# Degree sums from ScalarE's pick pass, a gather moved from TensorE to GpSimd, and a reordered seam in a two-step graph network kernel

## The chip, the cores and the metric

The kernel runs on one core of a Trainium2 chip. Its time is the device time of one execution in microseconds (us); the figure given is the median of three timed runs. A core has five engines that run their own instruction streams and meet through semaphores: TensorE (PE, matrix products; its weight loads are shown as PEld), VectorE (DVE), ScalarE (ACT), GpSimd (POOL) and SyncE (SP), which here only issues transfers. Sixteen DMA engines move data between DRAM and the on-chip memories.

## The reference

A graph with N = 3125 nodes and E = 53125 edges, sorted by destination; 128 channels per node, 32 features per edge. Two rounds of message passing share their weights:

```python
h = relu(layernorm(x))
for _ in range(2):
    m_ij = relu(concat(h[src], h[dst], edge_attr) @ We1 + be1) @ We2 + be2
    h = h + segment_sum(m_ij, dst, N)
out = x + h + bias
```

All is float32.

## The kernel before, in words

**Folding.** We1 is split by rows: `p = h @ We1[src part]` and `q = h @ We1[dst part]` are tables with one row a node, kept in DRAM (`p_tab`, `q_tab`). The pre-activation of an edge is `p[src] + q[dst] + edge_attr @ We1[edge part] + be1`. We2 comes after the sum over edges: the kernel sums relu'd rows per node into `msgT` and multiplies by We2 a tile of 128 nodes at a time. be2 counts once per edge, so each node's number of edges (its degree) is needed: `deg_one`, row 0, collected during step 0 only and used in both steps. Between the steps the tables are updated with products of `msgT` and the folded weights `w21` and of `deg_one` and `be21`.

**Groups.** Edges go in 104 groups of 512 (four tiles of 128). As edges are sorted, the destinations of a group lie in a window of 64 nodes. One iteration is four groups, u = 0 to 3, with buffers for each u; 26 iterations make a step (`STEPS = 2`, called step 0 and step 1). Per group and step:

- SP (`load_group`, `load_window`) loads indices, destination numbers, edge features and the window's q rows, each as soon as the buffer of four groups earlier is free, in one fixed order.
- GpSimd (`windowed_group`, L341) gathers `p[src]` with one indirect DMA per tile of 128 edges. It waits for VectorE's add (`sum_done`) of four groups earlier.
- ScalarE (`build_picks`, L441 and L444) makes a 64 x 512 matrix with a one where an edge's destination is a window node: |node - dst|, then relu(1 - that). Later it applies the relu to the pre-activations (`relu_group`, L448).
- TensorE (`pre_activation`, L595) multiplies picks, edge features and ones by the q window, We1's edge part and be1.
- VectorE (L871) adds the gathered p rows; L857 builds the 128 x 64 one-hot matrices of the message sum.
- TensorE (`sum_messages`, L625) adds up the messages by window node, four float32 products. In step 0 four more products (L631), of a column of ones with the one-hot's upper halves read as bf16, count the edges of each window node.
- VectorE (`add_messages`, L883 in step 0 and L885) adds both results into `deg_one` and `msgT`.

TensorE sums a group's messages two groups after its pre-activation.

**Fetched tiles.** In u = 1 and u = 3 (`PE_GROUPS`) the fourth tile is not gathered by GpSimd: TensorE fetches it. It lays the source numbers over the array (`spread_ids`, L613), VectorE compares them with all node numbers (`build_src_onehot`, L841), TensorE multiplies the one-hots by p in three bf16 parts, 25 products of 384 columns for one tile (`fetch_rows`, L605: 12 in the slot of an even u, 13 in that of the odd one), and VectorE joins the parts (`join_rows`, L848). So GpSimd issues 14 gathers an iteration. Only in the first iteration of step 0 it issues all 16.

**Node tiles.** From iteration 3 on, one finished tile of 128 nodes is updated per iteration (`update_tiles`, L657/L658 in step 0 and L661/L662 in step 1; `finish_tiles` on VectorE; `send_tiles` on ScalarE). The last two tiles come behind the last group: in step 0 with eight products (L647/L648), two adds (L900) and stores of the p and the q rows, which step 1's gathers wait for; in step 1 with four products (L661/L662), one add (L921) and one store to `out`.

**Order.** Each engine's order is written out by hand; loops (`Fori`) repeat one iteration, the first and last ones stand outside on some engines. The seam is the stretch between the last iteration of step 0 and the first of step 1. There VectorE builds the first two one-hots of step 1 (`build_src_onehot(s + 1, 0, ...)`) in front of the last add, and ScalarE two picks.

## Time and profile before

| | us |
|---|---|
| median of three runs | 977.73 |
| lowest, highest | 974.59, 978.33 |
| the profiled execution's own time | 976.25 |
| its span, first to last instruction | 974.3 |

| engine | busy us | share of the span |
|---|---|---|
| PE | 916.2 | 94% |
| PEld | 711.0 | 73% |
| POOL | 706.4 | 72% |
| DVE | 569.7 | 58% |
| ACT | 436.5 | 45% |

The mean granted TensorE clock is 0.966 of full speed. The profile describes one execution. Busy counts neither waits nor the issue of DMAs. POOL's busy time is almost all gathers: 730 of 945 ns. A matmul's record starts when it starts to read and its end is modelled, so products in a row overlap in the records: the distance between starts is what one costs. Float32 products are recorded as two passes each.

### The profile page before, as it was taken

The page shows a single profiled execution, that of the slowest core. Times are in us where ns is not written, and L with a number is a line of the kernel's source. Part 1 is how long each engine was busy: PE and PEld are TensorE (multiplying, and loading weights), DVE is VectorE, ACT ScalarE, POOL GpSimd, SP SyncE. Part 2 cuts the span into 40 slices and gives each one's busy share as a digit, 9 for nine tenths or more (in the row PEclk, how much of TensorE's full clock was granted, in tenths as well). Part 3 has the DMA queues.
Part 4 walks back from the last instruction along what each step waited for, and adds up shares of the span by engine and source line. Part 5 has one row for each costly group of instructions (what it writes and reads, how often), then busy time and mean ns, then how long its engine had stood idle before and what let it go on. Part 6 is the DMA issues. An engine that isn't in the chain of part 4 may idle for free.

```text
span 974.3 us, 25720 instructions
## 1 busy us (share of the span) xinstructions
PE 916.2 (94%) x6738; PEld 711.0 (73%) x6738; DVE 569.7 (58%) x1281; ACT 436.5 (45%) x785; POOL 706.4 (72%) x755
## 2 busy tenths in 40 slices
PE   5499999999999999999989889999999999999997
PEld 5377777777777777777757768777777777777775
DVE  7466566566666665666644555565655656556553
ACT  4644444454354444543523445354443544445442
POOL 6677777777777777767717777777777777777773
PEclk9689999999999999999979999999999999999998
DMA  6533444344443444433413344443434333343331
GB/s 193 139 103 108 113 114 112 110 116 112 107 119 109 115 110 109 116 109 108 114 41 104 104 111 107 109 115 103 115 104 112 110 108 112 106 109 108 111 111 46
DMA packets 118484, 106.76 MB, mean 110 GB/s; under 512 B 53654, under 2 KB 86812, under 8 KB 118460
## 3 DMA queue, kind: packets, MB, share of 16 engines
q1 hardware_dynamic: 82492, 52.75, 19.0%
q0 software_dynamic: 23360, 47.89, 18.7%
q10 hardware_dynamic: 12608, 5.84, 2.1%
q8 instruction: 11, 0.18, 0.1%
q14 instruction: 13, 0.11, 0.0%
HBM read 98.18 MB, written 8.19 MB: 109 GB/s over the span
## 4 chain that ended last, share of the span: by engine, by line
PE 52%; DMA 23%; issue 9%; POOL 8%; DVE 4%; SPq 1%; ACT 1%; DVEq 1%; POOLq 0%; ACTq 0%
PE bank L605 24%; DMA gath<-p_tab,src_idx 16%; PE bank L595 10%; PE bank L625 10%; DMA src_idx<-src_groups 8%; POOL gath L341 8%; PE bank L631 2%; PE bank L657 1%; PE bank L658 1%; PE bank L546 1%; DVE act_in L871 1%; PE bank L613 1%; SPq L247 0%; DVEq L876 0%; DVE rest L822 0%
## 5 line engine op out<-in xcount | busy, mean ns | idle before, releaser
L341 POOL DMA_INDIRECT gath<-p_tab,src_idx x730 | 690.1, 945 | 253.1 <-issue 198.9
L448 ACT ACTIVATE act_in<-act_in 128x512 f32<-128x512 f32 x208 | 129.9, 624 | 276.4 <-DVE act_in L871 268.9
L605 PE MATMUL bank<-p_parts,src_onehot 128*128 128x384 bf16 x1275 | 228.5, 331 | 6.2 <-DVE gath L848 3.3
L595 PEld LDWEIGHTS bank<-rhs,lhs 97*128 97x128 f32 x1664 | 216.9, 195 | 23.6 <-issue 9.5
L595 PE MATMUL bank<-rhs,lhs 97*128 97x128 f32 x1664 | 223.8, 278 | 8.8 <-DVE act_in L871 8.7
L605 PE MATMUL bank<-p_parts,hT 128*128 128x384 bf16 x1275 | 230.2, 332 | 1.5 <-DVE gath L848 1.3
L871 DVE TENSOR_TENSOR act_in<-bank,gath 128x512 f32<-128x512 f32 x208 | 142.4, 684 | 148.1 <-DMA gath<-p_tab,src_idx 106.3
L625 PE MATMUL bank<-onehot,act_in 128*128 128x64 f32 x1664 | 212.0, 271 | 4.2 <-issue 3.7
L625 PEld LDWEIGHTS bank<-onehot,act_in 128*128 128x128 f32 x1664 | 205.6, 194 | 4.6 <-issue 4.5
L441 ACT ACTIVATE lhs<-dst_rows,window_neg 64x512 f32<-64x512 int32 x208 | 147.6, 709 | 87.6 <-DVE tile_out L921 70.0
L605 PEld LDWEIGHTS bank<-p_parts,src_onehot 128*128 128x128 bf16 x1275 | 120.9, 100 | 83.6 <-issue 6.5
L605 PEld LDWEIGHTS bank<-p_parts,hT 128*128 128x128 bf16 x1275 | 121.2, 100 | 77.4 <-issue 6.3
L444 ACT ACTIVATE lhs<-lhs 64x512 f32<-64x512 f32 x208 | 131.0, 630 | 6.6
L841 DVE TENSOR_TENSOR src_onehot<-bank,node_ids 128x1536 bf16<-128x1536 bf16 x102 | 100.8, 988 | 53.4 <-PE bank L613 43.3
L841 DVE TENSOR_TENSOR hT<-bank,node_ids 128x1536 bf16<-128x1536 bf16 x102 | 99.8, 978 | 0.0
L857 DVE TENSOR_TENSOR onehot<-rel,bank 128x256 f32<-128x256 f32 x208 | 84.8, 407 | 15.8 <-ACT deg_one L430 15.8
L848 DVE TENSOR_REDUCE gath<-bank 128x128 f32<-128x384 f32 x102 | 56.4, 553 | 52.7 <-PE bank L605 51.9
L885 DVE TENSOR_TENSOR msgT<-msgT,bank 128x64 f32 x208 | 43.8, 211 | 56.7 <-PE bank L625 33.8
L469 ACT ACTIVATE p_parts<-tile_out 128x128 f32 (+1 forms) x23 | 7.1, 310 | 137.7 <-DVE tile_out L908 132.1
L883 DVE TENSOR_TENSOR deg_one<-deg_one,bank 1x64 f32 x104 | 21.2, 204 | 48.4 <-DVE gath L848 40.5
L631 PE MATMUL bank<-onehot,ones 128*1 128x64 bf16 x416 | 29.2, 192 | 0.0
L661 PE MATMUL bank<-w,msg_tile 128*128 128x128 f32 x46 | 11.0, 321 | 18.1 <-ACT msg_tile L455 13.8
(87 smaller groups left out, 307.4 us busy)
## 6 DMA issues: line engine op xcount, KB each, us to landing
dst_rows<-dst_row SPq DMA_DIRECT2D x208, 128.0 KB
lhs<-edge_t SPq DMA_DIRECT2D x208, 64.0 KB
gath<-p_tab,src_idx POOLq DMA_INDIRECT x730
rhs<-q_tab SPq DMA_DIRECT2D x208, 32.0 KB
src_idx<-src_groups SPq DMA_DIRECT2D x208, 2.0 KB
p_tab<-base_tab SPq DMA_DIRECT2D x6, 256.0 KB, 2.5
q_tab<-base_tab SPq DMA_DIRECT2D x6, 256.0 KB, 2.4
p_tab<-tile_out ACTq DMA_DIRECT2D x23, 64.0 KB
```

Source lines behind the costliest of these rows:

```text
L341: nc.gpsimd.indirect_dma_start(gath[:, u, j, :], None, p_tab[s], bass.IndirectOffsetOnAxis(ap=src_idx[:, u, j:j + 1], axis=0)).then_inc(ga ...
L441: nc.scalar.activation(picks, dst_rows[:, u, :], ACT.Abs, bias=window_neg[:, bass.ds(k, 1)]).then_inc(dst_far_ready, 1)
L444: nc.scalar.activation(picks, picks, ACT.Relu, bias=1.0, scale=-1.0).then_inc(picks_built, 1)
L448: nc.scalar.activation(act_in[:, u, :, :], act_in[:, u, :, :], ACT.Relu).then_inc(relu_done, 1)
L595: last = nc.tensor.matmul(bank[PRE_BANK[u]][:, j * C:(j + 1) * C], lhs[:, u, j * P:(j + 1) * P], rhs[:, u, :], start=True, stop=True)
L605: last = nc.tensor.matmul(fetched, src_onehots[u // SPREAD][:, t, :], p_parts[s][:, t, :, :].rearrange("p k c -> p (k c)"), start=(t == 0) ...
L625: last = nc.tensor.matmul(m[:, 0:WINDOW], act_in[:, u, j, :], onehot[:, u, j, :], start=(j == 0), stop=(j == TILES - 1))
L631: last = nc.tensor.matmul(m[0:1, WINDOW:2 * WINDOW], ones[:, :].bitcast(bf16)[:, 1:2], half, start=(j == 0), stop=(j == TILES - 1))
L841: nc.vector.tensor_tensor(src_onehots[u // SPREAD][:, t0:t1, :], src_ids[u // SPREAD].unsqueeze(1).to_broadcast([P, t1 - t0, P]), node_ids ...
L848: nc.vector.tensor_reduce(gath[:, PE_GROUPS[f], TILES - 1, :], fetched.rearrange("p (k c) -> p c k", k=PARTS), AX.X, ALU.add).then_inc(row ...
L857: nc.vector.tensor_tensor(onehot[:, u, :, :], rel[:, bass.ds(k, 1), :].rearrange("p g j -> p (g j)").unsqueeze(2) .to_broadcast([P, TILES, ...
L871: nc.vector.tensor_tensor(act_in[:, u, :, :].rearrange("p j c -> p (j c)"), bank[PRE_BANK[u]][:, :], gath[:, u, :, :].rearrange("p j c -> ...
```

## The change

It has these parts:

1. **Degrees.** In step 0 ScalarE's second pick pass also sums its output along the 512 edges (`accum_out`) into a column `deg_cols[:, u]` of 64 window nodes. TensorE turns it into a row with one float32 product with the identity, in place of the four bf16 products. As the column is reused every four groups, the pass waits for `msgs_summed` of four groups earlier, from iteration 1 on.
2. **Last fetched tile of step 0.** In step 0's last iteration GpSimd gathers the fourth tile of u = 3 (and of u = 2 as always), 15 gathers; TensorE does no fetch there for u = 2 and 3, VectorE no one-hots and no join for it; both raise the semaphores by hand. `rows_before` counts the extra gather.
3. **Seam order.** TensorE lays out the ids for step 1 ahead of the last message sum and not in the last iteration. VectorE does the last add (`add_gathered`) first, then the message adds; its one-hot for u = 0 of step 1 comes behind the last message add and ahead of the table adds, the one for u = 1 behind the split of the last tiles. ScalarE's second pick of step 1 comes behind the stores of the last tiles.
4. **End.** In step 1 the degree products of the last two tiles start two accumulations (banks 6 and 0) ahead of the last message sum; the message products finish them behind it. VectorE prepares the residual ahead of the last message add, and adds and ScalarE stores each tile on its own.
5. **Start.** SP issues the loads of groups 2 and 3 behind the stores of the p table, ahead of those of the q table.

The last iteration is written out behind the loop on GpSimd and TensorE, too.

```diff
 # sync
-            for u in range(U):
+            for u in range(2):
                 load_group(0, 0, u, True)
...
             for b, (t0, n) in enumerate(BATCHES):
+                if b == 0:
+                    for u in range(2, U):
+                        load_group(0, 0, u, True)
                 sp.wait_ge(q_staged, b + 1)
...
 # gpsimd
-                for j in range(TILES if first and s == 0 else by_dma[u]):
+                for j in range(TILES if whole else by_dma[u]):
...
-                        windowed_group(s, 0, u, s == 0)
-                    with pool.Fori(1, ITERS) as i:
+                        windowed_group(s, 0, u, s == 0, whole=s == 0)
+                    with pool.Fori(1, ITERS - 1) as i:
                         for u in range(U):
                             windowed_group(s, i, u, False)
+                    for u in range(U):
+                        windowed_group(s, ITERS - 1, u, False, whole=s < STEPS - 1 and u >= SPREAD)
...
 # scalar
-                nc.scalar.activation(picks, picks, ACT.Relu, bias=1.0, scale=-1.0).then_inc(picks_built, 1)
+                if s == 0 and not first:
+                    act.wait_ge(msgs_summed, done - U + 1)
+                nc.scalar.activation(picks, picks, ACT.Relu, bias=1.0, scale=-1.0,
+                                     accum_out=deg_cols[:, u:u + 1] if s == 0 else None).then_inc(picks_built, 1)
...
+            def send_tail(s):
+
+                for j, staged in enumerate(((tail_p_staged, s + 1), (tile_staged, s * TURNS + LOOP_TILES + 1))):
+                    act.wait_ge(*staged)
+                    act.dma_start(out[(LOOP_TILES + j) * P:(LOOP_TILES + j + 1) * P, :], tail_out[:, j, 0, :]
+                                  ).then_inc(stored, 16)
...
 # tensor
                 if s == 0:
-                    for j in range(TILES):
-
-                        half = onehot[:, u, j, :].bitcast(bf16).rearrange("p (n two) -> p n two", two=2)[:, :, 1]
-                        last = nc.tensor.matmul(m[0:1, WINDOW:2 * WINDOW],
-                                                ones[:, :].bitcast(bf16)[:, 1:2], half,
-                                                start=(j == 0), stop=(j == TILES - 1))
+                    last = nc.tensor.matmul(m[0:1, WINDOW:2 * WINDOW], deg_cols[:, u:u + 1], ident[0:WINDOW, 0:WINDOW],
+                                            start=True, stop=True)
...
+            def start_tail(s):
+
+                pe.wait_ge(tile_staged, s * TURNS + LOOP_TILES)
+                for j in range(TAIL_TILES):
+                    nodes = slice((LOOP_TILES + j) * P, (LOOP_TILES + j + 1) * P)
+                    nc.tensor.matmul(tail_bank[j][:, 0:C], deg_one[:, nodes], tail_rows[:, :], start=True, stop=False)
+
+            def finish_tail(s):
+
+                for j, done in enumerate((tail_p_prod, tile_prod)):
+                    nodes = slice((LOOP_TILES + j) * P, (LOOP_TILES + j + 1) * P)
+                    nc.tensor.matmul(tail_bank[j][:, 0:C], msgT[:, nodes], w2[:, :], start=False, stop=True).then_inc(done, 1)
...
-                    if not first or (s > 0 and u >= SPREAD):
+                    if closing and s < STEPS - 1 and u >= SPREAD:
+                        if u == SPREAD:
+                            pe.wait_ge(rows_joined, FETCHES * (s * ITERS + i) + 1)
+                            pe.sem_inc(rows_fetched, U - SPREAD)
+                    elif not first or (s > 0 and u >= SPREAD):
                         fetch_rows(s, i, u)
...
-                    with pe.Fori(LAG + 1, ITERS) as i:
+                    with pe.Fori(LAG + 1, ITERS - 1) as i:
                         windowed_iteration(s, i, False, True)
-                    for k in (GROUPS - 2, GROUPS - 1):
-                        sum_messages(s, s * GROUPS + k, k % U, False)
+                    windowed_iteration(s, ITERS - 1, False, True, closing=True)
+                    sum_messages(s, s * GROUPS + GROUPS - 2, (GROUPS - 2) % U, False)
+                    if s < STEPS - 1:
+                        pe.wait_ge(src_onehot_ready, U * ITERS)
+                        spread_ids(ITERS)
+                    else:
+                        start_tail(s)
+                    sum_messages(s, s * GROUPS + GROUPS - 1, (GROUPS - 1) % U, False)
...
 # vector
+                        for u in range(1, SPREAD):
+                            build_src_onehot(s, 0, u)
...
                     windowed_iteration(s, ITERS - 1, False, True, last=True)
+                    add_gathered(s, s * GROUPS + GROUPS - 1, rows_before(s, ITERS, U - 1), U - 1, False)
                     add_messages(s, bases[0], (s + 1) * GROUPS - 3, (GROUPS - 3) % U, False)
-                    if s < STEPS - 1:
-                        for u in range(1, SPREAD):
-                            build_src_onehot(s + 1, 0, u)
-                    add_gathered(s, s * GROUPS + GROUPS - 1, rows_before(s, ITERS, U - 1), U - 1, False)
                     add_messages(s, bases[1], (s + 1) * GROUPS - 2, (GROUPS - 2) % U, False)
                     if s < STEPS - 1:
                         split_tiles(s, LOOP_TILES - 1)
+                    else:
+                        keep_tail(s)
                     add_messages(s, bases[2], (s + 1) * GROUPS - 1, (GROUPS - 1) % U, False)
-                    finish_tiles(s, LOOP_TILES, n=TAIL_TILES)
+                    if s < STEPS - 1:
+                        build_src_onehot(s + 1, 0, 0)
+                    if s < STEPS - 1:
+                        finish_tiles(s, LOOP_TILES, n=TAIL_TILES)
+                    else:
+                        finish_tail(s)
```

## Rows read from the trace of the kernel before

**Rows 1.** The page's part 4: the chain that ended last, by engine.

```profile
PE 52%; DMA 23%; issue 9%; POOL 8%; DVE 4%; SPq 1%; ACT 1%; DVEq 1%; POOLq 0%; ACTq 0%
```

**Rows 2.** Two windows: busy time by engine, granted clock, DMA share, GB/s.

```profile
302.00:478.80 176.80, 176.80 (x1362) 135.14 (x1361) 110.50 (x261) 79.75 (x150) 132.31 (x140) 1.00 0.41 112
700.00:874.70 174.70, 165.85 (x1213) 130.25 (x1211) 100.29 (x200) 80.77 (x140) 132.01 (x141) 0.99 0.40 109
```

**Rows 3.** Timeline of GpSimd: start, length, instruction, idle time and releaser.

```profile
47.24 0.95 POOL L341 DMA_INDIRECT gath<-p_tab,src_idx  x1 [1.33 <-DVE act_in L871]
...
431.60 0.94 POOL L341 DMA_INDIRECT gath<-p_tab,src_idx  x1 [2.07 <-issue]
...
485.66 0.95 POOL L341 DMA_INDIRECT gath<-p_tab,src_idx  x1 [0.31 <-issue]
...
508.01 0.94 POOL L341 DMA_INDIRECT gath<-p_tab,src_idx  x1 [21.41 <-DMA p_tab<-tail_out]
...
961.44 0.94 POOL L341 DMA_INDIRECT gath<-p_tab,src_idx  x1 [0.30 <-issue]
```

**Rows 4.** Timeline of step 0: one group, the next fetches, and a relu.

```profile
326.13 1.00 PE L625 MATMUL bank<-onehot,act_in 128*128 128x64 f32 x8
327.06 0.28 PE L631 MATMUL bank<-onehot,ones 128*1 128x64 bf16 x4
327.27 2.12 PE L605 MATMUL bank<-p_parts,hT 128*128 128x384 bf16 x12
329.15 0.63 ACT L448 ACTIVATE act_in<-act_in 128x512 f32<-128x512 f32 x1 [3.23 <-DVE act_in L871]
329.23 1.06 PE L595 MATMUL bank<-rhs,lhs 97*128 97x128 f32 x8
332.65 2.28 PE L605 MATMUL bank<-p_parts,hT 128*128 128x384 bf16 x13
```

**Rows 5.** Timeline of TensorE in step 1, message sum and next fetch.

```profile
525.64 1.00 PE L625 MATMUL bank<-onehot,act_in 128*128 128x64 f32 x8
526.48 2.11 PE L605 MATMUL bank<-p_parts,src_onehot 128*128 128x384 bf16 x12
```

**Rows 6.** Forms of two lines: durations min/median/max in ns.

```profile
L631 PE MATMUL bank<-onehot,ones x416: 189/190/242, 50.1 to 501.1; 128*1 128x64 bf16 x139
...
L582 PE MATMUL bank<-ones,extremes x2: 163/164/165, 21.3 to 21.3; 128*1 128x1 f32 x2
```

**Rows 7.** Timeline of TensorE in step 1: a degree product, then transposes.

```profile
957.49 0.48 PE L662 MATMUL bank<-tail_rows,deg_tile 2*128 2x128 f32 x2
957.91 0.28 PE L613 MATMUL bank<-ident,fetch_ids 128*128 128x128 bf16 x2
```

**Rows 8.** Timeline of the seam between the steps.

```profile
491.71 2.28 PE L605 MATMUL bank<-p_parts,hT 128*128 128x384 bf16 x13
495.91 1.08 PE L625 MATMUL bank<-onehot,act_in 128*128 128x64 f32 x8
499.08 1.94 PE L625 MATMUL bank<-onehot,act_in 128*128 128x64 f32 x8 [1.88 <-issue]
501.85 0.80 PE L647 MATMUL bank<-w,msgT 128*128 128x128 f32 x2 [0.53 <-DVE msgT L885]
504.85 0.42 DVE L900 TENSOR_TENSOR tail_out<-bank,base_tab 128x256 f32<-128x256 f32 x1 [3.06 <-PE bank L648]
```

**Rows 9.** Window of the seam; last columns granted clock, DMA share, GB/s.

```profile
499.00:501.00 2.00, 1.92 (x10) 1.83 (x11) 0.00 (x0) 0.00 (x0) 0.00 (x0) 0.50 0.00 0
```

**Rows 10.** Timeline of the end of the kernel.

```profile
964.01 0.69 DVE L871 TENSOR_TENSOR act_in<-bank,gath 128x512 f32<-128x512 f32 x1 [0.93 <-DMA gath<-p_tab,src_idx]
965.46 1.62 PE L625 MATMUL bank<-onehot,act_in 128*128 128x64 f32 x8 [1.81 <-issue]
967.49 0.80 PE L661 MATMUL bank<-w,msgT 128*128 128x128 f32 x2 [0.41 <-DVE msgT L885]
970.56 0.42 DVE L921 TENSOR_TENSOR tail_out<-bank,tail_out 128x256 f32<-128x256 f32 x1 [2.79 <-PE bank L662]
```

More of the change, by code:

```diff
@@ L216, in rows_before @@
             first = s == 0 and isinstance(i, int) and i == 0
-            return by_dma[u] * (s * ITERS + i) + (0 if first else TILES - by_dma[u])
+            closed = u >= SPREAD and (s > 0 or (isinstance(i, int) and i == ITERS))
+            return by_dma[u] * (s * ITERS + i) + (TILES - by_dma[u]) * ((not first) + closed)
         def outside_flag(eng):
@@ L663, in update_tiles, with windowed_iteration @@
                 last.then_inc(tile_prod, 1)
-            def windowed_iteration(s, i, first, tile, first_tile=False):
+            def windowed_iteration(s, i, first, tile, first_tile=False, closing=False):
                 for u in range(U):
@@ L669, in windowed_iteration @@
                         update_tiles(s, i - LAG, first_tile and s == 0)
-                    if u == U - 1:
+                    if u == U - 1 and not closing:
                         pe.wait_ge(src_onehot_ready, U * (s * ITERS + i) + U)
@@ L927, in windowed_iteration @@
                 for u in range(U):
-                    if u < U - 1 and not opening and not (first and u + 1 < SPREAD):
+                    closing = last and s < STEPS - 1
+                    if closing and SPREAD <= u + 1 < U:
+                        if u == SPREAD:
+                            dve.sem_inc(src_onehot_ready, U - SPREAD)
+                    elif u < U - 1 and not opening and not (first and u + 1 < SPREAD):
                         build_src_onehot(s, i, u + 1)
@@ L936, in windowed_iteration @@
                         add_gathered(s, seq, it, (u - 1) % U, opening)
-                    if u == U - 1 and not (last and s == STEPS - 1):
+                    if u == U - 1 and not last:
                         build_src_onehot(s, i + 1, 0)
@@ L940, in windowed_iteration @@
                         split_tiles(s, i - LAG - 1)
-                    if u in PE_GROUPS and not opening:
+                    if closing and u == PE_GROUPS[-1]:
+                        dve.wait_ge(rows_fetched, U * (s * ITERS + i) + U)
+                        dve.sem_inc(rows_joined, 1)
+                    elif u in PE_GROUPS and not opening:
                         join_rows(s, i, PE_GROUPS.index(u))
@@ L947, in windowed_iteration, with finish_tail, keep_tail @@
                     finish_tiles(s, i - LAG, first_tile)
+            def finish_tail(s):
+                for j, (made, done) in enumerate((((tail_p_prod, s + 1), tail_p_staged),
+                                                  ((tile_prod, s * TURNS + LOOP_TILES + 1), tile_staged))):
+                    dve.wait_ge(*made)
+                    nc.vector.tensor_tensor(tail_out[:, j, 0, :], tail_bank[j][:, 0:C], tail_out[:, j, 1, :], ALU.add
+                                            ).then_inc(done, 1)
+            def keep_tail(s):
+                dve.wait_ge(p_stored[s], 16 * TURNS)
+                dve.wait_ge(q_stored[s], 16 * TURNS)
+                keep_residual(LOOP_TILES, TAIL_TILES, tail_out[:, :, 1, :])
+                dve.wait_ge(residual_kept, LOOP_TILES + 1)
             def general_group(s, g):
```

20 lines of the change are left out of this document (15 added, 5 removed).

## The prediction

> **What bounds the kernel now.** Read first the chain of waits [rows 1]: TensorE holds 52% of it, DMA 23%, GpSimd 8%. That is a mixture of two regimes, so read two windows next [rows 2]: 176.8 us of step 0, all of it busy on TensorE, and 174.7 us of step 1 with TensorE busy for 165.9. Then the timelines. In step 0 the 13-product fetch of one iteration starts at 332.65 and that of the ninth after it at 491.71 [rows 4, 8]: 17.67 us an iteration, set by TensorE. In step 1 GpSimd sets the time: from its start of the step at 508.01 to its last gather at 961.44 [rows 3] are 363 steps of 1.249 us, one unbroken row of gathers, and 14 of them, an iteration, take 17.49. So in step 0 TensorE is only 0.2 us an iteration behind GpSimd, and in step 1 no TensorE saving counts. What counts is (a) TensorE per iteration of step 0, down to GpSimd's limit, (b) when GpSimd starts step 1, (c) what follows the last gather.
>
> **Degree products, 104 groups.** First the present price. In step 0 the message sum starts at 326.13 and the next fetch at 327.27, 1.14 us later [rows 4]; in step 1, without degree products, it is 0.84 [rows 5]. So they cost 0.30 a group, though the four stream in little: start to start they are 0.03 apart (0.28 in all less 0.19 for the last, over three [rows 4, 6]). Of the rest about 0.09 is lost ahead of the first and 0.09 behind the last, where the next weight load is not pulled ahead; a single product pays both as well. The new product is float32, with one weight column and 64 moving columns, in two recorded passes. Nearest row: the float32 product with one weight column [rows 6], 0.164 a pass for one moving column. A pass of 128 columns takes 0.111 in a row of such (eight in 1.06 less the 0.17 that the last overlaps, 329.23 in [rows 4]), so 64 columns add 0.055: 0.055 to the second pass, 0.22 for that, less the 0.07 by which a next load starts ahead of a modelled end (327.27 against 327.34). That makes 0.20 behind the loss of entry, against 0.21 now (327.06 to 327.27). The dear bound: a lone float32 product of 128 columns takes 0.42 to the next [rows 7], for 64 columns 0.31, +0.10 a group. The cheap bound: nothing is lost around it, 0.11 for 0.30, -0.19. I take +0.01, near the row with the same weight shape: +1.0 us over some 100 groups, with -1 to +4 likely, and -19 (cut by GpSimd, below) to +10 as ends.
>
> Of the streaming itself the rows say that one recorded float32 pass of 128 columns takes 0.111, twice 128 cycles of 2.4 GHz. The Trainium skill, "FP8 and Floating Point Precision", TensorE Precision Notes, speaks against a saving: true FP32 makes four passes through the array. By that rule the one new product streams 4 x 64 columns, as the four old ones did, and the edit gives exactly 0; the sum would be 1.0 us less than mine. The trace agrees, as two recorded passes of twice the length are four.
>
> Around it: ScalarE's second pick pass now sums its output as well. No row has that; I bound it by 0 and by a second pass of 0.63 (the relu's length, [rows 4]). In the loop it is covered. The new wait holds that pass until the sum of four groups earlier: in this turn until 327.3, when the group's products end. Queued behind it are the relu of the same turn, which starts at 329.15 today since VectorE's add ends only then, and, on TensorE, the pre-activation that reads the picks, which lies behind the fetch of 332.65 [rows 4]. So 1.2 us are spare for the relu beside a pass of 0.63, and 6 for the picks: cost 0, and still 0 if the pass takes twice as long. Ahead of the loop two such passes stand on ScalarE's way to the first groups: +0.2 (0 to 1.3).
>
> **Start.** Putting the loads of groups 2 and 3 behind the p stores on SP lets the stores, and GpSimd, go earlier. But GpSimd then stands until 47.24 for VectorE's first add [rows 3], which hangs on ScalarE's set-up and VectorE's splitting, neither moved. The q stores are moved behind those loads, but SP waits for ScalarE's staging there. Gain 0 (it could be up to the 1.33 of that stop only if the add came earlier too).
>
> **The seam.** Before: the last 13-product fetch starts at 491.71, the last sum but one at 495.91, the last at 499.08 at half clock (1.94 against 1.08), the table products at 501.85, the first half is added at 504.85, GpSimd restarts at 508.01 [rows 3, 8]. Removed from TensorE ahead of 495.91: a fetch of 12 (327.27 to 329.23, 1.96) and one of 13 (2.28 less 0.16), and the id transposes move behind: 4.2. So the last sum but one starts at 491.7 and ends, with its degree product and the transposes, at 492.9. The last sum also needs the last add and relu. The pre-activation of the last group starts at 491.71 + 2.12 - 4.2 = 489.6 and takes 1.06, the add 0.69, the relu 0.63 [rows 4, 10]: 492.0. VectorE no longer has a source one-hot, message adds and a split in front of that add, so TensorE's own order is the later one; I take 493.05, which is 6.0 earlier. TensorE has then hardly stood still, so I expect 2.4 GHz where [rows 9] show the granted clock at 0.50, which is 1.2 GHz: the sum takes 1.0 less, and the four products to 504.85 take 1.65 (four of 0.42, [rows 7]) for 3.0, about 1.25 less. VectorE's one-hot for the next step, moved ahead of the adds, lies under those products. Together 8.2: GpSimd restarts at 499.8, plus the 1.0 above. If the clock falls as before it is 6.0. The extra gather: the last is at 485.66 now, one more at 486.91, and its data are used 2.57 after a start (961.44 to 964.01, [rows 3, 10]), at 489.5, ahead of the last add by over 1 us: hidden; without that cover 1.25. The q half, the split and the next step's fetch shift with it. ScalarE's second pick of the next step, moved behind the tail's sends, is read only behind that fetch of 25 products: 0. Late next is the store to p_tab, 504.85 to 508.01, which stays.
>
> **The end.** The last sum starts at 965.46, the first tail product at 967.49, four of 0.73 follow, the add is at 970.56 [rows 10]. Two of the four now run in the 1.8 us idle ahead of 965.46. The last add follows two products instead of four (-1.46) and is half as wide (-0.13); at full clock sum and products would give another 1.25. I take -2.2 (-1.6 to -2.9). The last iterations written out behind the loops of GpSimd and TensorE: 0, with 0 and 2 as bounds (GpSimd's longest stop inside step 0 is 2.07, [rows 3]).
>
> **Sum**, against the profiled execution's own 976.25 (span 974.3 and 1.95 around it): +1.0 + 0.2 - 8.2 - 2.2 gives 967.05. That execution stood 1.5 below the median of 977.73 and inside the runs (974.59 to 978.33), so I add 0.95 for a median: **968.0 us**.
>
> **Rivals.**
> - *GpSimd becomes the bound in step 0.* If the new product loses nothing around it, TensorE needs less than 17.47 an iteration. GpSimd sheds its stops (1.77 of the 2.07, the 0.3 and small ones, 2.7 in all): its last gather starts at 485.66 - 2.7 + 1.25 = 484.2, is used at 486.8, the relu is done at 488.2, and the last sum comes 10.9 earlier, at half clock as now. 976.25 - 10.9 - 2.2 + 0.2 + 0.95 = 964.3. For it: the 0.164 of [rows 6]. Against: the losses around every short product of [rows 4, 7].
> - *The product is as dear as the lone one of [rows 7]*: +10 for +1.0: 977.0, no change. For it: the same type, few weight rows. Against: 128 weight columns there, one here.
> - *What the seam sheds was hidden.* VectorE's order or GpSimd's extra tile sets the last sum, or the clock falls in the shorter iteration, and half of the 8.2 stays away: 972.1.
> - *Slower.* Place: each degree product of step 0. Each of its two passes loses 0.09 ahead and 0.09 behind as if alone: 0.11 + 3 x 0.09 = 0.38 behind the loss of entry, +0.17 a group, +17: 984.0. It decides from +0.10 a group, where it eats seam and end together. For it: weights of 64 rows and one column, a shape that no row has. Against: in [rows 7] two passes together lose 0.2.
>
> **Chances.** Forecast 55%, GpSimd bound 14%, dear product 12%, hidden seam 12%, slower 7%. A difference under 0.5% (4.9 us) counts as no change. Faster: 52 + 14 + 7 = 73%. Slower: 7 and 2 of the dear product, 9%. Same: the remaining 18%. The range for 8 in 10 reaches from below the GpSimd case (963) into the dear product's lower part (975.5).
>
> **What would show it.** Right: in step 0 a fetch starts 1.10 to 1.18 us behind its message sum; an iteration near 17.7; the last sum of step 0 near 494, GpSimd's restart near 501, and 453.4 from there to its last gather; two tail products in the gap ahead of the last sum, and about 10.7 us from the last gather's start to the end of the span. Wrong: a distance of 1.22 or more (dear or slower), iterations of 17.5 (GpSimd), or ScalarE's pick pass releasing TensorE inside the loop.

## The result and the profile after

The changed kernel takes 966.67 us (median of 4 runs, 965.15 to 967.45) beside 976.52 for the kernel before in the same session: a ratio of 0.9893, interval 0.9874 to 0.9911. A second measurement of it gave 966.78 (966.16 to 967.11, 5 runs), ratio 0.9895 [0.9877, 0.9914]. The forecast was 968.0, with 963.0 to 975.5 as its range. The profiled execution took 966.99, its span is 965.1.

Its page, parts 1 and 4 (busy time by engine; the chain that ended last, by engine). It answers [rows 1].

```profile
PE 909.4 (94%) x6503; PEld 700.5 (73%) x6503; DVE 567.9 (59%) x1279; ACT 448.2 (46%) x889; POOL 708.6 (73%) x756
...
PE 49%; DMA 28%; POOL 9%; issue 7%; DVE 4%; ACT 1%; SPq 1%; POOLq 0%; DVEq 0%; ACTq 0%
```

Shares of this kind say little: TensorE is at 94% as before. The timeline of GpSimd says where the time went; it answers [rows 3].

```profile
48.49 0.94 POOL L347 DMA_INDIRECT gath<-p_tab,src_idx  x1 [1.34 <-DVE act_in L916]
...
432.22 0.94 POOL L347 DMA_INDIRECT gath<-p_tab,src_idx  x1 [1.26 <-issue]
...
487.44 0.94 POOL L347 DMA_INDIRECT gath<-p_tab,src_idx  x1 [0.30 <-issue]
...
501.06 0.94 POOL L347 DMA_INDIRECT gath<-p_tab,src_idx  x1 [12.68 <-DMA p_tab<-tail_out]
...
955.00 0.94 POOL L347 DMA_INDIRECT gath<-p_tab,src_idx  x1 [0.30 <-issue]
```

The idle time ahead of step 1's first gather fell from 21.41 to 12.68. The whole span can be cut at five events that both traces have. VectorE's first add is at 45.68 before and 46.92 after; the first fetch of step 0's last iteration at 478.19 and 478.70.

| stretch | before | after | difference | forecast |
|---|---|---|---|---|
| start to VectorE's first add | 45.68 | 46.92 | +1.24 | +0.2 |
| from there to the last iteration of step 0 | 432.51 | 431.78 | -0.73 | +1.0 |
| from there to GpSimd's restart | 29.82 | 22.36 | -7.46 | -8.2 |
| restart to GpSimd's last gather | 453.43 | 453.94 | +0.51 | 0 |
| last gather to the end of the span | 12.86 | 10.10 | -2.76 | -2.2 |
| sum | 974.3 | 965.1 | -9.2 | -9.2 |

The sum came out as forecast because the errors of the terms (+1.04, -1.73, +0.74, +0.51, -0.56) cancel. That the total is right to 0.1 us is luck; no single term is.

Busy time by engine in the two windows of [rows 2], changed kernel (last three columns: granted clock, DMA share, GB/s):

```profile
302.00:478.80 176.80, 176.80 (x1285) 132.80 (x1285) 110.82 (x262) 83.46 (x190) 132.89 (x142) 1.00 0.44 112
700.00:874.70 174.70, 165.97 (x1200) 129.59 (x1199) 100.06 (x200) 81.43 (x140) 132.34 (x140) 0.98 0.43 109
```

TensorE still stands nowhere in the window of step 0, with the same instructions otherwise and one float32 product for four of bf16. GpSimd has little room left behind it: from 48.49 to 487.44 it issues 350 gathers, which at 1.249 take 437.2 of the 438.95 us. One group in the timeline of step 0, and what ScalarE does there; it answers [rows 4].

```profile
310.58 0.63 ACT L454 ACTIVATE lhs<-lhs 64x512 f32<-64x512 f32 x1 [1.87 <-PE bank L651]
312.30 0.63 ACT L459 ACTIVATE act_in<-act_in 128x512 f32<-128x512 f32 x1 [1.00 <-DVE act_in L916]
...
326.92 1.00 PE L648 MATMUL bank<-onehot,act_in 128*128 128x64 f32 x8
327.85 0.27 PE L651 MATMUL bank<-ident,deg_cols 64*1 64x64 f32 x2
328.06 2.12 PE L628 MATMUL bank<-p_parts,hT 128*128 128x384 bf16 x12
```

From the message sum to the next fetch 1.14 us, as before (326.13 to 327.27). The pick pass (310.58) now waits for the degree product, L651; the relu (312.30) still waits for VectorE alone. The sum over the edges is an instruction of its own. Over the whole kernel, by form:

```profile
L454 ACT ACTIVATION_READ_ACCUMULATOR lhs<-lhs 64x1 f32 x104 | 19.4, 187 | 0.0
L651 PE MATMUL bank<-ident,deg_cols 64*1 64x64 f32 x208 | 28.2, 215 | 0.0
```

The seam, timeline of the changed kernel, answering [rows 8], and the granted clock in its windows, answering [rows 9]:

```profile
491.41 0.69 DVE L916 TENSOR_TENSOR act_in<-bank,gath 128x512 f32<-128x512 f32 x1 [0.43 <-PE bank L618]
492.34 1.10 PE L648 MATMUL bank<-onehot,act_in 128*128 128x64 f32 x8
493.38 0.27 PE L651 MATMUL bank<-ident,deg_cols 64*1 64x64 f32 x2
493.70 1.06 PE L648 MATMUL bank<-onehot,act_in 128*128 128x64 f32 x8
495.49 0.49 PE L679 MATMUL bank<-w,msgT 128*128 128x128 f32 x2 [0.53 <-DVE msgT L930]
495.91 0.51 PE L680 MATMUL bank<-be,deg_one 1*128 1x128 f32 x2
496.35 0.80 PE L679 MATMUL bank<-w,msgT 128*128 128x128 f32 x2
497.08 0.79 PE L680 MATMUL bank<-be,deg_one 1*128 1x128 f32 x2
497.90 0.42 DVE L945 TENSOR_TENSOR tail_out<-bank,base_tab 128x256 f32<-128x256 f32 x1 [1.60 <-PE bank L680]
```

```profile
493.00:495.00 2.00, 1.96 (x19) 1.52 (x17) 1.06 (x5) 0.00 (x0) 0.00 (x0) 1.00 0.28 94
495.00:497.00 2.00, 1.51 (x6) 1.09 (x6) 1.21 (x3) 0.00 (x0) 0.00 (x0) 0.81 0.01 4
497.00:499.00 2.00, 2.00 (x7) 1.48 (x6) 0.42 (x1) 0.20 (x1) 0.00 (x0) 0.50 0.00 0
```

The last sum runs at full clock (1.06 for 1.94) without a stand ahead of it. Behind it TensorE stands 0.53 us for the message add. The first table product still takes 0.42 to the next, the third 0.73: the clock falls to 1.2 GHz some 0.8 us after the first has begun (0.81 as the mean from 495 to 497 puts the fall near 496.24, 2.5 behind the start of the last sum). VectorE's last add (491.41) waits for TensorE, not for the extra gather's data.

The end, answering [rows 10]:

```profile
957.17 0.71 PE L660 MATMUL bank<-tail_rows,deg_one 2*128 2x128 f32 x4
959.05 1.08 PE L648 MATMUL bank<-onehot,act_in 128*128 128x64 f32 x8 [1.18 <-ACT act_in L459]
960.59 1.23 PE L666 MATMUL bank<-w,msgT 128*128 128x128 f32 x4 [0.47 <-DVE msgT L930]
961.43 0.72 DVE L1006 TENSOR_TENSOR tail_out<-bank,tail_out 128x128 f32<-128x128 f32 x2 [0.89 <-PE bank L666]
```

The two degree products lie in the gap ahead of the last sum, two message products and two adds behind it.

### The profile page after: what moved, and what is told of

Same layout as the page of the kernel before. It is cut to its first block, busy times and chain, and to the rows that moved or that the text cites. A ratio compares the mean times of both kernels' runs of the same rounds, so it can differ in the third digit from the quotient of the medians.

```text
span 965.1 us, 25437 instructions
## 1 busy us (share of the span) xinstructions
PE 909.4 (94%) x6503; PEld 700.5 (73%) x6503; DVE 567.9 (59%) x1279; ACT 448.2 (46%) x889; POOL 708.6 (73%) x756
## 4 chain that ended last, share of the span: by engine, by line
PE 49%; DMA 28%; POOL 9%; issue 7%; DVE 4%; ACT 1%; SPq 1%; POOLq 0%; DVEq 0%; ACTq 0%
PE bank L628 23%; DMA gath<-p_tab,src_idx 20%; PE bank L618 10%; PE bank L648 9%; POOL gath L347 9%; DMA src_idx<-src_groups 8%; PE bank L651 2%; PE bank L689 1%; PE bank L690 1%; DVE act_in L916 1%; PE bank L569 1%; PE bank L636 1%; SPq L250 0%; DVE rest L867 0%; DMA x_sb<-x 0%
## 5 line engine op out<-in xcount | busy, mean ns | idle before, releaser
L628 PE MATMUL bank<-p_parts,hT 128*128 128x384 bf16 x1250 | 225.9, 332 | 2.1 <-DVE gath L893 1.3
L628 PEld LDWEIGHTS bank<-p_parts,hT 128*128 128x128 bf16 x1250 | 118.8, 100 | 78.9 <-issue 6.7
L886 DVE TENSOR_TENSOR hT<-bank,node_ids 128x1536 bf16<-128x1536 bf16 x100 | 97.8, 978 | 0.0
L651 PE MATMUL bank<-ident,deg_cols 64*1 64x64 f32 x208 | 28.2, 215 | 0.0
```

Source lines behind the costliest of these rows:

```text
L628: last = nc.tensor.matmul(fetched, src_onehots[u // SPREAD][:, t, :], p_parts[s][:, t, :, :].rearrange("p k c -> p (k c)"), start=(t == 0) ...
L651: last = nc.tensor.matmul(m[0:1, WINDOW:2 * WINDOW], deg_cols[:, u:u + 1], ident[0:WINDOW, 0:WINDOW], start=True, stop=True)
L886: nc.vector.tensor_tensor(src_onehots[u // SPREAD][:, t0:t1, :], src_ids[u // SPREAD].unsqueeze(1).to_broadcast([P, t1 - t0, P]), node_ids ...
```

## The experiments

All ratios are against the kernel before, timed beside them (its medians: 976.52 to 977.50). Where two variants are compared their medians come from different numbers of runs and, mostly, from different sessions; the changed kernel lies between 965.15 and 967.45 in nine.

### The degree edit alone

The kernel before with part 1 of the change only:

```diff
-                nc.scalar.activation(picks, picks, ACT.Relu, bias=1.0, scale=-1.0).then_inc(picks_built, 1)
+                if s == 0 and not first:
+                    act.wait_ge(msgs_summed, done - U + 1)
+                nc.scalar.activation(picks, picks, ACT.Relu, bias=1.0, scale=-1.0,
+                                     accum_out=deg_cols[:, u:u + 1] if s == 0 else None).then_inc(picks_built, 1)
```

> The kernel before with the degree edit alone (accumulated second pick pass, the wait, one float32 product for four bf16). Theory (the product costs what the four cost): message sum to next fetch 1.13 to 1.14 us, iterations of step 0 within 0.05 us of 17.67, time 1 us below to 1 us above before, no change. Rival (fewer instructions save): the distance falls to about 1.0 and the time by 3 to 5 us, until GpSimd's 17.49 an iteration sets it. Rival (accumulating passes slow ScalarE's set-up): the first add is 0.2 to 1.3 later and nothing else moves.

Measured: 976.26 us, ratio 0.9995 [0.9984, 1.0006], 12 runs, beside a median of 977.05 before. First add at 45.62 (45.68 before), last gather of step 0 at 485.75 (485.66). As expected there is no change of the time beyond its interval, and the +0.2 for ScalarE's set-up is not seen. The timeline of TensorE gives the sign. The same two fetches as at 332.65 and 491.71 in [rows 4, 8]:

```profile
333.01 2.28 PE L609 MATMUL bank<-p_parts,hT 128*128 128x384 bf16 x13
...
491.78 2.28 PE L609 MATMUL bank<-p_parts,hT 128*128 128x384 bf16 x13
```

The nine iterations between them take 158.77 us for 159.06, 17.64 each for 17.67. All nine traces with one float32 product have 17.64 between a fetch near 306 and one near 482, both with the four bf16 products 17.67 to 17.68. So the product gains 0.03 us an iteration, 0.8 in a step, where I had forecast that it costs 1.0.

### No degree product, and two

First the changed kernel without the product (the degrees, and with them be2's part of the output, are then wrong; the rest runs as it is); then with the product issued twice:

```diff
-                    last = nc.tensor.matmul(m[0:1, WINDOW:2 * WINDOW], deg_cols[:, u:u + 1], ident[0:WINDOW, 0:WINDOW],
-                                            start=True, stop=True)
```

```diff
+                    for _ in range(2):
+                        last = nc.tensor.matmul(m[0:1, WINDOW:2 * WINDOW], deg_cols[:, u:u + 1], ident[0:WINDOW, 0:WINDOW],
+                                                start=True, stop=True)
```

> The changed kernel without any degree product in step 0; the degrees are then meaningless, the rest runs as it is. Theory (GpSimd limits step 0 at 17.49 an iteration): message sum to next fetch 0.84, but iterations of step 0 17.5 and not 16.5; GpSimd in one row from the loop's start to the last gather near 486; last sum at half clock; time 2 to 4 us below the changed kernel, 963 to 965. Rival (TensorE alone sets step 0): 0.29 x 100, 29 us less, 938.

> The changed kernel with the float32 degree product of each group in step 0 issued twice (same operands, same result). It prices one such product while its neighbours are short too, and shows whether TensorE still bounds step 0. Taking the product away altogether gained only 1 to 3 us over 104 groups, because GpSimd is then the limit. If TensorE bounds step 0 with the product there, the second one costs its distance to the first, by the forecast's working 0.11 to 0.20 a group: +11 to +21 us, 978 to 988. If GpSimd's row of gathers is the bound already (rival), part of that is slack: step 0 grows by less than 10 us, below 976.5.

Measured: 965.93 without (ratio 0.9893 [0.9875, 0.9911], 4 runs), 977.41 with two (1.001 [0.9999, 1.0021], 10 runs). Both lie just outside what was expected: 0.9 above the 963 to 965, 0.6 below the 978 to 988. One window of step 0 without the product, then its GpSimd timeline at the seam:

```profile
302.00:478.80 176.80, 168.69 (x1211) 129.77 (x1210) 110.22 (x261) 87.07 (x192) 133.52 (x143) 1.00 0.46 113
```

```profile
484.99 0.94 POOL L347 DMA_INDIRECT gath<-p_tab,src_idx  x1 [0.30 <-issue]
498.75 0.94 POOL L347 DMA_INDIRECT gath<-p_tab,src_idx  x1 [12.82 <-DMA p_tab<-tail_out]
```

Step 0 with two products, timeline of TensorE:

```profile
328.76 1.00 PE L648 MATMUL bank<-onehot,act_in 128*128 128x64 f32 x8
329.70 0.38 PE L652 MATMUL bank<-ident,deg_cols 64*1 64x64 f32 x4
330.01 2.29 PE L628 MATMUL bank<-p_parts,src_onehot 128*128 128x384 bf16 x13
```

With two, sum to fetch takes 1.25 for 1.14, so the second product costs 0.11 a group; GpSimd's last gather of step 0 comes 9.9 us later (497.34 for 487.44) from a first add 0.5 earlier: 10.4 over 104 groups, of the 11.4 that 0.11 each would make. TensorE bounds step 0 to within 1 us. Without the product sum to fetch is 0.84 as in [rows 5] (331.57 to 332.41), but TensorE now stands 8.1 us in the window, and the last gather comes only 2.5 sooner, 0.8 of it because the first add did (46.16 for 46.92). The product's 0.30 a group is 31 us of TensorE; taking it away shortens step 0 by 1.7, the span by 2.7 (962.4 for 965.1) and the median by 0.7: GpSimd's row is the limit just below, 350 gathers in the 437.26 from 47.73 to 484.99, 1.249 each. That is the first rival's mechanism; the changed kernel stands above its point.

### The gather kept on TensorE

The changed kernel with part 2 undone: TensorE fetches the last tile of step 0, the new order stays. VectorE builds and joins for that fetch again, and `rows_before` counts as before.

```diff
-                        windowed_group(s, ITERS - 1, u, False, whole=s < STEPS - 1 and u >= SPREAD)
+                        windowed_group(s, ITERS - 1, u, False)
...
-                    if closing and s < STEPS - 1 and u >= SPREAD:
-                        if u == SPREAD:
-                            pe.wait_ge(rows_joined, FETCHES * (s * ITERS + i) + 1)
-                            pe.sem_inc(rows_fetched, U - SPREAD)
-                    elif not first or (s > 0 and u >= SPREAD):
+                    if not first or (s > 0 and u >= SPREAD):
```

> The changed kernel with part 2 alone undone: in the last iteration of step 0 TensorE fetches the fourth tile of u = 3 again (12 and 13 products), GpSimd gathers 14 tiles there; the new order of the seam stays. My theory says that the moved gather is what brings the seam forward: TensorE has 4.1 us more ahead of the last message sum, so GpSimd restarts some 3.5 to 4.2 us later behind its last gather plus the 1.25 that the extra gather took, near 504.5 instead of 501.1, and the time is about 970.5 (969.5 to 971). The rival (the reordering does it, the fetch was hidden behind VectorE and GpSimd) says within 1 us of the changed kernel, 966 to 967.5. It also shows the reordering's own share: before's seam, from last gather to restart, is 22.3, the changed one 13.6.

Measured: 971.82 us, ratio 0.9943 [0.9926, 0.996], 4 runs: 5.1 above the changed kernel and 0.8 above the range that was expected (969.5 to 971); the rival's 966 to 967.5 falls. Its timeline at the seam:

```profile
498.17 1.08 PE L647 MATMUL bank<-onehot,act_in 128*128 128x64 f32 x8 [0.34 <-issue]
499.97 0.80 PE L678 MATMUL bank<-w,msgT 128*128 128x128 f32 x2 [0.53 <-DVE msgT L925]
502.97 0.42 DVE L940 TENSOR_TENSOR tail_out<-bank,base_tab 128x256 f32<-128x256 f32 x1 [2.19 <-PE bank L679]
506.12 0.94 POOL L346 DMA_INDIRECT gath<-p_tab,src_idx  x1 [18.95 <-DMA p_tab<-tail_out]
```

First adds are alike (46.98, 46.92). The last sum comes 4.47 later than in the changed kernel (498.17 for 493.70), which is the 4.1 of the two fetches and a stand of 0.34; the clock is at half from the first table product on (0.73 apart), which costs 0.60 more; the restart is 5.06 later. So of the seam's 7.46 the moved gather brings 5.1. Of the other 2.4, the order brings 1.5 ahead of the last sum, and about 1.0 is the full clock under that sum. This last part can't be put down to the order. The kernel before with the degree edit alone has the old order, and its last sum of step 0 ran at full clock too, behind a stand as long as before's:

```profile
499.14 1.08 PE L629 MATMUL bank<-onehot,act_in 128*128 128x64 f32 x8 [1.88 <-issue]
```

It goes from last sum to add in 4.90 (499.14 to 504.04), for 5.77 before and 4.80 here. With part 5 alone, in the old order as well, the sum takes 1.80. GpSimd's extra gather cost nothing: VectorE's last add waits for TensorE.

### The start order

The changed kernel with part 5 undone, and the kernel before with part 5 alone:

```diff
-            for u in range(2):
+            for u in range(U):
                 load_group(0, 0, u, True)
```

> The changed kernel with SP's start order put back. In the changed kernel the first add of step 0 was at 46.92 instead of 45.68 us. Theory S (the reordered loads delay ScalarE's or TensorE's set-up): the first add returns to about 46.0 (only the accumulating passes' 0.2 are left) and the time is about 1 us below the changed kernel's 966.7. Rival (the 1 us is scatter of the first loads and of the set-up): first add between 46.0 and 47.0 as chance has it, time equal within 0.5 us of the changed kernel.

> The kernel before with part 5 alone: SP issues the loads of groups 2 and 3 behind the stores of the p table. The forecast gave it 0. The changed kernel's first add came 1.24 us late (46.92 for 45.68), and with part 5 undone still 0.68 late (46.36), while part 1 alone came at 45.62. If the order of SP is what delays, the first add here is at 46.0 to 46.9 and the first gather near 26.5, and the time is 976.0 to 977.5 beside a before of 976.5. If the lateness is scatter of single executions, the first add is near 45.7 and the time equal to before within 0.3 us.

Measured: 966.46 (966.03 to 966.53, 5 runs; ratio 0.9896 [0.9881, 0.9912]) and 977.77 (ratio 1.0007 [0.9998, 1.0016], 12 runs). Part 5 gains nothing. In the second the first stop of GpSimd ends at 47.69, for 47.24 in [rows 3].

The first add lies at 45.95 to 46.98 in the nine profiled executions with the new order (mean 46.5) and at 45.62, 45.68, 46.02 and 46.36 in the four with the old one. So part 5 may cost some 0.5, and the rest of the +1.24 is scatter; with ranges that overlap this isn't settled.

### Without the new end

The changed kernel with part 4 undone (`finish_tiles` and `send_tiles` for the last two tiles in step 1 too):

```diff
-                    else:
-                        start_tail(s)
...
-                    if s < STEPS - 1:
-                        update_tiles(s, LOOP_TILES, False, TAIL_TILES)
-                    else:
-                        finish_tail(s)
+                    update_tiles(s, LOOP_TILES, False, TAIL_TILES)
```

> The changed kernel without part 4: the last two tiles of step 1 as in the kernel before. Theory: from the last gather's start to the end of the span 12.9 us again instead of 10.1, everything before it unmoved; time 2.8 us above the changed kernel, 969.4. Rival (the clock and not the products made that gain): the last sum at full clock again and only 1.5 us lost.

Measured: 969.52 us, ratio 0.9927 [0.9908, 0.9946], 4 runs; last gather to the end 13.37 us for 10.10. The end is worth about 3, and not by the clock: that stretch is 12.9 to 13.9 us in the four traces with the old end and 9.8 to 11.1 in the nine with the new one. With the last sum at full clock (1.08) it is 13.1 in the old form (part 5 alone) and 10.1 in the new, with the last sum at half clock (1.94) 13.9 (degree edit alone) and 11.0 (the filled seam, below). This kernel has the changed kernel's seam, instruction for instruction, and its trace shows something else there:

```profile
495.74 0.49 PE L677 MATMUL bank<-w,msgT 128*128 128x128 f32 x2 [0.53 <-DVE msgT L923]
496.99 0.48 PE L678 MATMUL bank<-be,deg_one 1*128 1x128 f32 x2
497.40 0.76 PE L677 MATMUL bank<-w,msgT 128*128 128x128 f32 x2
```

All four products of the p half run at full clock (0.42 apart), and the fall comes after them. GpSimd restarts 12.98 behind its last gather, for 13.62. So the moment of the fall scatters between executions of the same seam: by the granted clock 2.4 to 2.5 us behind the start of the last sum in three traces and 3.5 in this one. With two degree products it is 4.5, and there too the p half runs at full clock.

The same pair shows what scatters in step 0. Here is TensorE's first fetch in the changed kernel, then in this one:

```profile
56.33 3.58 PE L628 MATMUL bank<-p_parts,src_onehot 128*128 128x384 bf16 x12
```

```profile
55.65 4.02 PE L626 MATMUL bank<-p_parts,src_onehot 128*128 128x384 bf16 x12
```

The granted clock rises from 0.50 to 1.00 near 59.3 in the one and near 60.6 in the other, 12.4 and 14.3 behind VectorE's first add, and the fifth add comes 14.1 and 15.0 behind the first. The eleven traces of kernels that neither drop nor double the degree product fall into two sets: the fifth add at 13.95 to 14.2 where the clock rose 12.1 to 12.6 behind the first add (before and six others), at 14.85 to 15.0 where it rose at 13.9 to 14.3 (four). From 306 us on TensorE's iterations are alike in both sets.

### Filling the stand behind the last sum

The changed kernel with four bf16 products of 256 columns while TensorE stands for the message add; nobody reads them.

```diff
+                    if s < STEPS - 1:
+                        pe.wait_ge(tile_staged, s * TURNS + LOOP_TILES)
+                        for _ in range(4):
+                            nc.tensor.matmul(bank[6][:, 2 * C:4 * C], ident16[:, :],
+                                             p_parts[0][:, 0, 0:2, :].rearrange("p k c -> p (k c)"), start=True, stop=True)
                     pe.wait_ge(msgs_added, (s + 1) * GROUPS)
```

> The changed kernel with four bf16 products of 256 columns, whose result is not read, behind the last message sum of step 0, where TensorE stands 0.53 us for the message add. They ask whether that stand is what lowers the clock inside the table products. If so, the granted clock stays at 1.00 until GpSimd's restart is decided, four products take 1.7 instead of 2.4, and the restart comes 0.6 to 0.7 sooner behind the last sum, time 966.0. If the clock falls for what TensorE did earlier or whatever it does (rival), it falls at the same place, 2.6 to 2.9 us behind the start of the last sum, and the time stays at 966.7.

The changed kernel was timed once more in the same session:

> The changed kernel once more, so that the three kernels of this call stand against it on one chip: 966.7 (965.2 to 967.5), restart of GpSimd 13.6 behind its last gather of step 0.

Measured: 966.3 (964.57 to 967.0), ratio 0.9885 [0.9866, 0.9904], beside 966.78 (966.16 to 967.11), 5 runs each. Windows of the filled seam:

```profile
495.00:497.00 2.00, 2.00 (x12) 1.35 (x12) 1.21 (x3) 0.00 (x0) 0.00 (x0) 1.00 0.04 12
497.00:499.00 2.00, 1.97 (x10) 1.29 (x10) 0.42 (x1) 0.42 (x1) 0.00 (x0) 1.00 0.12 37
```

The granted clock stays at full through all eight table products, and the restart is 12.98 behind the last gather, 0.7 sooner, as the theory of the stand has it. But a restart of 12.98 was also seen without any filler, in the section before, and the ranges of the times overlap. The fall comes 6.1 us behind the start of the last sum here, and at 2.4 to 4.5 in the five traces that have this seam and its stand (with two degree products among them). That the stand lowers the clock is not shown; the next section has a trace that speaks against it.

### Degree work taken ahead in the seam

What part 4 does at the end, done in the seam: the last group's degree product ahead of the last sum, the degree halves of the p products in the stand behind it, in two banks. (The general path, for edges outside the windows, isn't adapted; this graph doesn't take it.)

```diff
+                        last_degrees(s, s * GROUPS + GROUPS - 1, (GROUPS - 1) % U)
                         pe.wait_ge(src_onehot_ready, U * ITERS)
                         spread_ids(ITERS)
...
+                    if s < STEPS - 1:
+                        tail_degrees(LOOP_TILES)
...
+            def tail_degrees(t):
+
+                pe.wait_ge(last_deg_added, 1)
+                for j in range(TAIL_TILES):
+                    nc.tensor.matmul(tail_bank[j][:, 0:C], deg_one[0:1, (t + j) * P:(t + j + 1) * P], be21[:, 0:C],
+                                     start=True, stop=False)
```

> The changed kernel, and in its seam what part 4 does at the end: the last group's degree product goes ahead of the last message sum, VectorE adds it on its own, and the degree products of the p half of the last two tiles run on TensorE in the 0.5 us that it stands between the last sum and the table products (and 0.3 more); only two message products stand behind the message add, in two banks, with two adds of one tile each. If the clock fell because of that stand, it now stays up: the products take 0.85 behind the message add for 2.4 before, two adds take 0.55 for 0.42, so GpSimd restarts 1.3 to 1.5 us sooner behind the last sum, time about 965.2. If the clock falls all the same, two products of 0.72 take 1.45: 0.8 to 0.9 sooner, 965.8. The rival, that something else (the store to the p table alone, or GpSimd) holds the restart, says no gain: 966.7.

The same with SP's order as before the change:

> The changed kernel with the last group's degree work of step 0 taken ahead (as in early_degrees) and SP's order at the start as before the change. If the 1.4 us of early_degrees come from the seam alone and SP's order is worth nothing, this is 965.2 (964.8 to 965.6), seam 12.0 from last gather to restart. If SP's order costs about 0.5 by a later first add, it is 964.8 and the first add comes before 46.0. If the gain of early_degrees was its early first add of that one execution, its time here equals the changed kernel's.

Measured: 965.3 (964.41 to 965.47, 4 runs), ratio 0.988 [0.9864, 0.9896]; and 965.07 (964.72 to 965.65, 5 runs), ratio 0.9881 [0.9862, 0.9899], where the changed kernel had 966.16 to 967.11 in the same session. These two ranges don't meet: this is the fastest kernel of the study, 1.7 below the changed one (whose lowest run in the other session was 965.15). Seam of the first, timeline, and the window behind it:

```profile
493.59 1.06 PE L650 MATMUL bank<-onehot,act_in 128*128 128x64 f32 x8
494.58 0.71 PE L669 MATMUL bank<-be,deg_one 1*128 1x128 f32 x4
495.28 0.52 PEld L696 LDWEIGHTS bank<-w,msgT 128*128 128x128 f32 x4 [0.19 <-DVE msgT L960]
496.24 0.28 DVE L978 TENSOR_TENSOR tail_out<-bank,base_tab 128x128 f32<-128x128 f32 x1
499.25 1.04 POOL L349 DMA_INDIRECT gath<-p_tab,src_idx  x1 [11.11 <-DMA p_tab<-tail_out]
```

```profile
496.00:498.00 2.00, 1.89 (x8) 1.13 (x7) 0.60 (x4) 0.42 (x1) 0.00 (x0) 0.70 0.23 69
```

From the last sum to the restart 5.66 for 7.36, with the store unchanged behind it. The filled seam, where the clock stayed up but the degree products stood behind the message add, has 6.71; so of the 1.70 about 1.05 is the work taken ahead and 0.65 the full clock. The clock did fall here, near 496.8 (0.70 as the mean from 496 to 498), 3.2 us behind the start of the last sum, although TensorE stood only 0.19 ahead of the table products; the p half was through by then. In the second kernel it fell 5.7 behind. With the stand filled the fall thus came at 3.2, 5.7 and 6.1, without at 2.4 to 4.5: what sets its moment stays open. Last gather to restart is 12.06 and 12.04 in the two kernels, 13.62 and 13.71 in the changed one. With SP's old order the time is 965.07 for 965.3, a difference that these runs can't tell from none.

## Why the forecast came out, and where its steps missed

- **Which engine bounds what.** As forecast. TensorE is busy for all of the 176.80 in step 0; a second product adds 10.4 over 104 groups; without the product GpSimd takes over after 1.7 us. Step 1 is one row of gathers again: 453.94, and between 453.37 and 454.04 in the thirteen traces of the study.
- **Degree product, +1.0.** The step "0.20 behind the loss of entry" gave 1.15 from sum to fetch; measured 1.13 to 1.14 (1.14 to 1.15 before), so +0.01 a group became -0.01. The stretch of the loop was 0.7 shorter, not 1.0 longer, and 25 iterations of 17.64 for 17.67 make 0.8 of it. The sign of this term was wrong. A single pair of traces would not settle that: first add to last gather of step 0, less the extra gather, was 439.1 to 440.2 in nine traces with the new product and 439.98 and 440.95 in the two with the old, since the clock's rise at the start moves it by 0.9. The dear product and the slower case fall. The Trainium skill, "FP8 and Floating Point Precision", TensorE Precision Notes, has float32 make four passes, which by the forecast gives exactly 0 for this edit: the measured -0.8 in a step is 0.8 from it and 1.8 from my +1.0. The second product's 0.11 is again twice the time of one recorded pass.
- **ScalarE's pick pass.** Cost 0 in the loop, right, and for the reason given: relu and picks had slack. The size differed: the bound of a second pass of 0.63 was far too high, it is 0.187. The Trainium skill, "VectorE: DVE Perf Modes", Two Vector instructions with no wait between them, says that an instruction which also writes out its accumulator is two, the main one and an accumulator read; this trace shows the same on ScalarE, 104 reads of 187 ns.
- **Start.** The step that missed most against its size: +0.2 for ScalarE, SP's order at 0. Measured +1.24 in the profiled execution; part 1 alone has its first add within 0.1 of before; by the means SP's order may make some 0.5, which isn't settled, and the rest is scatter of single executions.
- **Seam, -8.2.** Its first term, 6.0, was right: the last sum came 5.38 sooner, 5.89 once the 0.51 by which the last iteration began late is taken off. The rest, 2.25 by the full clock, was too large (and its 1.25 for the products should have read 1.35, as 1.65 for 3.0): the sum gave its share (1.06 for 1.94), the four products not, since the clock fell inside them (2.4 from first product to add, for 1.65 forecast and 3.0 before). Last sum to add is 4.20 for 5.77: 1.57 of 2.25. "TensorE has then hardly stood still, so I expect 2.4 GHz" is the step that failed. In the seam of the changed kernel the clock fell as well, 2.4 to 4.5 us behind the start of the last sum, after TensorE had worked almost without a stand, while in the old order one trace of three kept full clock under the whole last sum, behind a stand of 1.88. So the sum's share was in part luck, and the length of the stand alone does not decide it. The store and its wait are 3.16 as before. The "hidden seam" rival had its clock half in this, and nothing of the engines' order in it.
- **End, -2.2.** Mechanism right, size low: -2.76 (-3.3 against the variant without part 4, 3.0 and 2.9 where the clock was alike). From the start of the last sum to the end of the adds it is 3.10 (959.05 to 962.15) for 5.52 (965.46 to 970.98): 2.42. The 1.25 that I named for the full clock and did not count came in part: sum to products is 1.54 for 2.03. The remaining 0.37 lies behind the adds, where two stores of a tile go in place of one of two.
- **Profile to median, +0.95.** The profiled executions of before and after stood on different sides of their medians; after, it was 0.3 above. So 0.95 of the 1.3 between 968.0 and 966.67 is this term.

## What to carry to other kernels

When a step's first transfer waits for the last sum of the step before, count what stands on the critical engine ahead of that sum, and hand it to whoever waits anyway: one gather of 1.25 us on GpSimd removed 4.1 of TensorE and brought 5.1. Work that doesn't depend on the last result belongs ahead of it or in the stand behind it: at the end this gave 3 us, in the seam 1.4 to 1.7 more. Where two engines bound a loop within 1% of each other, a saving on one is soon cut off by the other (31 us taken from TensorE brought 1.7), and a cost on it counts almost in full (10.4 of 11.4). Before a difference of 1 us between two traces is explained, look for when the clock rose and fell in each.

## What was not expected of the hardware

- The granted clock fell from 1.00 to 0.50 while TensorE was working, after a stand of only 0.53 us and, from 487 to 495, windows with 1.96 to 2.00 busy of 2.00 ahead of it; and it fell at 2.4 to 3.5 us behind the start of the last sum in traces of the same seam.
- A float32 product with one weight column and 64 moving columns took 0.11 to the next like it, and 0.21 to the next fetch, what four bf16 products of 64 columns took, to within 0.01.
- The accumulated output of a 64 x 512 pass of ScalarE took 187 ns in an instruction of its own, and left the pass at 630 ns.
- Executions with the same product differ by 1.1 us in the 440 of step 0, and 0.9 of that is made within 15 us of the first add, where the granted clock rises 12.1 to 12.6 or 13.9 to 14.3 behind that add. GpSimd's stop near 432, 0.9 to 1.8 us, always stands ahead of the 323rd gather (at 440.78 with two products; it is missing without the product) and does not move TensorE. Its cause is open.
